# One expert tile fewer, and VectorE's scatter wait moved behind the copy of the transposed tile

### What does this kernel compute?

```python
xt = layernorm(x).reshape(T, d)                # T = 4096, d = 128
logits = xt @ Wg                               # E = 8 experts
idx1, idx2 = the two largest logits            # gates by softmax, w1 and w2 from them
C = 2 * K * T // e                             # K = 2: 2048 places for each expert
xe = zeros(e, C, d); xe[idx1, pos1] += xt; xe[idx2, pos2] += xt
h = gelu(einsum('ecd,edf->ecf', xe, W1) + b1)  # F = 512
ye = einsum('ecf,efd->ecd', h, W2) + b2
out = ye[idx1, pos1] * w1 + ye[idx2, pos2] * w2
x = x + tanh(g_ffn) * out
```

### Which lines change?

The number of tiles goes from 72 to K * T // P + E - 1 = 71, the most that 8192 rows in eight experts can fill. 71 is not a multiple of four, so a last group of three is written out on every engine behind the loops. In VectorE's `early`, the copy of the transposed tile to `xtT` now stands ahead of the copy of the row numbers to `dest`, and so ahead of its two waits, for the load of the tile and for the scatter of four tiles ago.

```diff
-    NT = 72
-    assert NT % 4 == 0 and NT * P > K * T + (E - 1) * (P - 1) and S == P and D == P
+    NT = K * T // P + E - 1
+    NI, NV = NT // 4, NT % 4
+    assert NV == 3 and NT * P > K * T + (E - 1) * (P - 1) and S == P and D == P
...
-            def turn(i, v, ahead):
+            def turn(i, v, end=4 + 2):
                 for part, k in ((early, 2), (front, 1), (back, 0)):
-                    if v + k < 4 or ahead:
+                    if v + k < end:
                         part(i + (v + k) // 4, (v + k) % 4)
...
-            with eng.Fori(1, NI - 1) as i:
+            with eng.Fori(1, NI) as i:
                 for v in range(4):
-                    turn(i, v, True)
-            for v in range(4):
-                turn(NI - 1, v, False)
+                    turn(i, v)
+            for v in range(NV):
+                turn(NI, v, NV)
...
-            with sp.Fori(1, NT // 4) as i:
+            with sp.Fori(1, NI) as i:
                 for v in range(4):
                     load_tile(i, v)
+            for v in range(NV):
+                load_tile(NI, v)
...
             for v in range(4):
-                sp.wait_ge(y_out[v], 16 * (NT // 4))
+                sp.wait_ge(y_out[v], 16 * (NI + (v < NV)))
...
+            def scatter_tile(i, v):
+
+                wait_alone(pool, y_ready[v], i)
+                nc.gpsimd.indirect_dma_start(y_dram, bass.IndirectOffsetOnAxis(ap=dest[:, v, :], axis=0), y_s[:, v, :],
+                                             None, bounds_check=last_row, oob_is_err=False).then_inc(y_out[v], 16)
+
+            with pool.Fori(1, NI + 1) as i:
                 for v in range(4):
...
+                    scatter_tile(i, v)
+            for v in range(NV):
+                scatter_tile(NI + 1, v)
...
-            with act.Fori(1, NT // 4) as i:
+            with act.Fori(1, NI) as i:
                 for v in range(4):
                     gelu(i, v)
+            for v in range(NV):
+                gelu(NI, v)
...
                 V.tensor_copy(ex_cur[:, v, :], ex_sb[:, bass.ds(e, 1), :].rearrange("p e f -> p (e f)")).then_inc(ex_ready, 1)
+                dve.wait_ge(xt_psum, t + 1)
+                V.tensor_copy(xtT[:, v % 2, :], X_BANK[v % 2][:, 0:P]).then_inc(xtT_ready, 1)
                 wait(dve, xt_loaded[v], i * 16 + 16)
                 wait(dve, y_out[v], i * 16)
                 V.tensor_copy(dest[:, v, :], xt[:, v, D:D + 1].bitcast(U32)).then_inc(dest_ready, 1)
-                dve.wait_ge(xt_psum, t + 1)
-                V.tensor_copy(xtT[:, v % 2, :], X_BANK[v % 2][:, 0:P]).then_inc(xtT_ready, 1)
```

More of the change, by code:

```diff
@@ L290, in tiles @@
         def tiles(eng, early, front, back):
-            NI = NT // 4
-            def turn(i, v, ahead):
+            def turn(i, v, end=4 + 2):
                 for part, k in ((early, 2), (front, 1), (back, 0)):
-                    if v + k < 4 or ahead:
+                    if v + k < end:
                         part(i + (v + k) // 4, (v + k) % 4)
@@ L302, in tiles @@
             for v in range(4):
-                turn(0, v, True)
-            with eng.Fori(1, NI - 1) as i:
+                turn(0, v)
+            with eng.Fori(1, NI) as i:
                 for v in range(4):
-                    turn(i, v, True)
-            for v in range(4):
-                turn(NI - 1, v, False)
+                    turn(i, v)
+            for v in range(NV):
+                turn(NI, v, NV)
         block = es.enter_context(nc.Block())
@@ L468, in _ @@
             last_row = pool.snap(K * T - 1)
-            with pool.Fori(1, NT // 4 + 1) as i:
+            def scatter_tile(i, v):
[3 more added lines that the diff above has]
+            with pool.Fori(1, NI + 1) as i:
                 for v in range(4):
-                    wait_alone(pool, y_ready[v], i)
-                    nc.gpsimd.indirect_dma_start(y_dram, bass.IndirectOffsetOnAxis(ap=dest[:, v, :], axis=0), y_s[:, v, :],
-                                                 None, bounds_check=last_row, oob_is_err=False).then_inc(y_out[v], 16)
+                    scatter_tile(i, v)
+            for v in range(NV):
+                scatter_tile(NI + 1, v)
             for k in range(NC):
```

### What did one profiled run look like?

The page is one execution under the profiler, slowest core; times in us unless marked ns, Lnnn a source line. Parts: engine busy times, 40 slices in busy tenths (PEclk is TensorE's granted clock), DMA queues, the critical chain, the costliest instruction groups (busy, mean ns, idle before and its releaser), DMA issues.

```text
span 395.3 us, 13832 instructions
## 1 busy us (share of the span) xinstructions
PE 313.9 (79%) x4010; PEld 254.6 (64%) x4011; DVE 273.1 (69%) x1088; ACT 223.6 (57%) x660; POOL 222.0 (56%) x368
## 2 busy tenths in 40 slices
PE   1689899999999999876305899999999998999200
PEld 0345666666666666655204899999999998999200
DVE  3868999999999999965662454554555545545296
ACT  2368887778777778753012455555555554555140
POOL 2523467777777787777730455554555545545262
PEclk9989999999999999999555999999999999999855
DMA  7953322222221200101132121221222221221296
GB/s 197 302 156 109 109 95 81 84 82 83 77 72 68 75 30 30 36 28 37 49 81 47 49 60 55 60 66 60 63 60 62 54 67 51 63 60 35 78 356 204
DMA packets 40333, 33.91 MB, mean 86 GB/s; under 512 B 5047, under 2 KB 33113, under 8 KB 40289
## 3 DMA queue, kind: packets, MB, share of 16 engines
q1 hardware_dynamic: 35360, 24.65, 21.5%
q0 software_dynamic: 4352, 8.43, 6.1%
q10 hardware_dynamic: 576, 0.26, 0.3%
HBM read 18.02 MB, written 15.83 MB: 86 GB/s over the span
## 4 chain that ended last, share of the span: by engine, by line
PE 36%; POOL 19%; DMA 13%; issue 12%; DVE 7%; ACT 3%; SPq 1%; POOLq 0%; DVEq 0%; ACTq 0%
PE main_scores L680 12%; PE main_scores L694 11%; POOL expert_rows L430 11%; DMA choice_rows<-y_s,dest 9%; PE main_scores L613 3%; POOL rstd L457 3%; PE mixed L654 2%; POOL x_all L437 2%; DVE x_all L903 2%; DVE x_all L907 2%; POOL rstd L450 1%; POOL values L446 1%; DMA yc<-choice_rows 1%; PE max_scores L671 1%; PE mixed L628 1%
## 5 line engine op out<-in xcount | busy, mean ns | idle before, releaser
L472 POOL DMA_INDIRECT choice_rows<-y_s,dest x72 | 80.1, 1112 | 88.7 <-DVE y_s L884 76.5
L537 ACT ACTIVATE hT<-main_scores,ex_cur 128x128 f32<-128x128 f32 x288 | 82.3, 369 | 77.7 <-PE main_scores L680 69.9
L680 PE MATMUL main_scores<-xtT,ex_cur 128*128 128x128 f32 x576 | 81.6, 285 | 2.9 <-DVE xtT L879 2.0
L762 DVE TENSOR_REDUCE negmax<-max_scores 128x8 bf16<-128x1024 f32 x64 | 77.7, 1214 | 6.1 <-PE max_scores L581 5.9
L694 PE MATMUL main_scores<-w_sb,hT 128*128 x576 | 80.3, 282 | 0.4 <-ACT hT L537 0.4
L680 PEld LDWEIGHTS main_scores<-xtT,ex_cur 128*128 128x128 f32 x576 | 71.1, 194 | 9.2 <-DVE xtT L879 7.4
L430 POOL DMA_INDIRECT expert_rows<-xrow,slot_i x64 | 64.2, 1003 | 16.8 <-issue 16.1
L874 DVE COPY ex_cur<-ex_sb 128x644 f32 x72 | 35.8, 498 | 51.6 <-issue 36.8
L694 PEld LDWEIGHTS main_scores<-w_sb,hT 128*128 128x128 f32 x576 | 69.8, 191 | 1.8 <-issue 0.6
L519 ACT ACTIVATE probs<-main_scores 128x1024 f32<-128x1024 f32 x64 | 62.0, 1021 | 8.0 <-issue 5.0
L613 PE MATMUL main_scores<-qT,kT 32*128 32x512 f32 x256 | 37.8, 656 | 4.9 <-ACT mT L495 4.4
(11 more groups left out here) (132 smaller groups left out, 482.0 us busy)
## 6 DMA issues: line engine op xcount, KB each, us to landing
xt<-expert_rows SPq DMA_DIRECT2D x72, 64.5 KB, 1.8
choice_rows<-zeros SPq DMA_DIRECT2D x16, 256.0 KB, 2.2
yc<-choice_rows SPq DMA_DIRECT2D x16, 256.0 KB, 5.7
ex_sb<-in_L_ffn_W_dram SPq DMA_DIRECT2D x4, 512.0 KB, 4.4
w_sb<-in_L_ffn_W_dram SPq DMA_DIRECT2D x4, 512.0 KB, 4.8
out_dram<-x_all SPq DMA_DIRECT2D x8, 256.0 KB, 3.4
x_all<-in_x_dram SPq DMA_DIRECT2D x5, 384.0 KB, 5.8
ctx_all<-in_ctx_dram SPq DMA_DIRECT2D x5, 384.0 KB, 6.1
```

The source lines that it names most:

```text
L472: nc.gpsimd.indirect_dma_start(y_dram, bass.IndirectOffsetOnAxis(ap=dest[:, v, :], axis=0), y_s[:, v, :], None, bounds_check=last_row, oob ...
L537: last = nc.scalar.activation(hT[:, v % 2, c, :], H_BANK[v % 2][:, c * P:c * P + P], ACT.Gelu, bias=ex_cur[:, v, FF + D + c:FF + D + c + 1])
L680: last = nc.tensor.matmul(H_BANK[v % 2][:, c * P:c * P + P], ex_cur[:, v, c * P:c * P + P], xtT[:, v % 2, :], start=True, stop=True)
L762: V.tensor_reduce(negmax[:, m % 3, 2 * h:2 * h + 2, 0:J], S_ALL[:, :].rearrange("p (g j k) -> p g j k", g=2, j=J), AX.X, ALU.max, negate=T ...
```

### How fast was the old version?

| | before |
|---|---|
| time, median of 3 runs | 398.5 us (396.56 to 400.17) |
| profiled execution's own time | 397.14 us |
| span of its profile | 395.3 us |
| PE busy | 313.9 us (79%) |
| VectorE (DVE) busy | 273.1 us (69%) |
| ScalarE (ACT) busy | 223.6 us (57%) |
| GpSimd (POOL) busy | 222.0 us (56%) |
| mean bandwidth | 86 GB/s |

### Faster or slower?

The edit saved 2.5% of the run time.

The changed kernel takes 388.27 us (median of 10 runs, 387.09 to 389.67), the kernel before, beside it, 398.3 us (396.4 to 400.17). The ratio is 0.9753, 95% interval 0.973 to 0.9776. The profiled execution took 388.82 us, with a span of 386.7 us.

A forecast was written before the change was run, and what follows sets the result against it. The prediction took TensorE, with almost no idle time in the tile loop, as the bound. From 398.5 us it took 2.1 us for the tile and 6 us for the order: 390.4, say 390.5 us, range 386 to 395.5 us.

The forecast's parts named there:

- Step one: In VectorE's tile loop, the scatter wait delays the transposed copy, and TensorE's weight loads wait 7.4 us for that copy.
- Step two: In the tile loop, the new order gains 6 of the 7.4 us that TensorE's weight loads wait.
- Step three: After the change, most of a late scatter is absorbed: TensorE needs the bias add only two tiles later; some returns.
- Step four: The tile left out is worth one step of the tile loop, 2.1 us.
- The way to end slower: Bias add behind scatter wait holds TensorE every second tile, 0.15 us more per tile, 407 us; slower by over 1%: 0.04.

### Why was the prediction right?

The forecast was 390.5 us with 386 to 395.5 us; measured were 388.27 us. The gain was 10.0 us where 8.1 us had been summed up (2.1 us for the tile and 6 us for the order), so one term was too small: the order's.

**The main cause.** VectorE copied the row numbers only after the scatter of four tiles ago had landed, and the copy of the transposed tile, for which TensorE waits, stood behind that in VectorE's program. Nothing in the data ties the two together. With the order alone changed and 72 tiles kept, the kernel took 389.98 us instead of 398.31 us, a gain of 8.3 us. With everything changed but the scatter wait put back ahead of the transposed copy, it took 394.75 us instead of 388.27 us: 6.5 of the 8.3 us hang on the place of that wait. The last 1.9 us (396.61 us with the old order and 71 tiles, less 394.75 us) came when the row-number copy too went behind the transposed copy. A cause for that share is only argued: in the timeline before, a released row-number copy started 0.10 us ahead of the transposed copy behind it (226.14 and 226.25 us), and in some 20 tiles TensorE's weight loads stood behind that pair; 20 times 0.10 us is 2 us. The listed waits of the weight loads don't bear this out: they are 6.8 us with the old order and 7.0 us with only the scatter wait put back.

**Step one, the scatter wait delays TensorE: held.** In a stretch of the chain of waits before, from 240 to 262 us, the order of events can be followed piece by piece (start, length, what):

```profile
252.12 0.30 DVE y_s L884
...
253.25 2.39 DMA choice_rows<-y_s,dest
...
255.69 0.04 issue
255.73 0.06 DVE dest L877
...
255.84 0.30 DVE xtT L879
...
256.18 1.16 PE main_scores L680 x8
```

The bias add is done at 252.42 us, the scatter's DMA takes 2.39 us from its start at 253.25 us, and within 0.6 us of its landing the row-number copy, the transposed copy and the matmuls follow one another. The piece then repeats, at 261.73 us with 2.36 us. On such a transfer, the Trainium skill, in "DMA: Bandwidth & Descriptors", in its section on the anatomy of one DMA on the GpSimd path, gives a fixed cost of about 2 us, most of it the receipt of the write in the target memory. The trace before is near that size, with a median of 2.4 us from issue to landing, but it doesn't split it.

**Step two, the size of the gain from the order: too small.** The prediction took 6 of the 7.4 us that the page listed as weight loads waiting for the transposed copy. With the order alone changed the kernel gained 8.3 us, more than the whole list, and the term that was mis-sized is this one. The listed wait fell by 5.5 us, from 7.4 to 1.9 us, while the 71 steps from the first to the last output matmul became 8.0 us shorter, 151.1 to 143.2 us. So some 2.5 us were gained where no wait is listed.

Sorting the steps by their place in a round of four tiles shows where. These are medians of the time from the start of one tile's output matmuls to the next, in us, over tiles 4 to 67, which the loop does. The first step is the one from a round's first tile to its second:

| step | before | order alone | changed kernel | changed kernel, scatter wait put back ahead |
|---|---|---|---|---|
| first | 2.06 | 1.99 | 1.99 | 1.99 |
| second | 1.97 | 1.91 | 1.91 | 1.97 |
| third | 2.22 | 1.93 | 1.93 | 2.21 |
| fourth, over the jump back to the loop's start | 2.23 | 2.21 | 2.21 | 2.24 |

The third step is 0.29 us shorter, and there the wait is listed: in 17 of the 18 third steps before, 5.2 us in all. The first and second steps are 0.07 and 0.06 us shorter, though a wait is listed in only two of those 36; 18 times 0.13 us is 2.3 us, about what the list lacks. With the scatter wait put back the second and the third step are as long as before and the first stays short, so the first step's share goes with the place of the row-number copy. A third step (288.79 to 290.96 us), a fourth, a first and a second one before:

```profile
288.79 1.06 PE L694 MATMUL main_scores<-w_sb,hT 128*128 x8
...
289.62 0.29 DVE L879 COPY xtT<-max_scores 128x128 f32<-128x128 f32 x1
...
289.96 0.97 PEld L680 LDWEIGHTS main_scores<-xtT,ex_cur 128*128 128x128 f32 x8 [0.24 <-DVE xtT L879]
...
290.96 1.13 PE L694 MATMUL main_scores<-w_sb,hT 128*128 x8
...
293.20 1.15 PE L694 MATMUL main_scores<-w_sb,hT 128*128 x8
...
293.96 0.28 DVE L879 COPY xtT<-max_scores 128x128 f32<-128x128 f32 x1
...
294.30 1.15 PE L680 MATMUL main_scores<-xtT,ex_cur 128*128 128x128 f32 x8
...
295.29 1.13 PE L694 MATMUL main_scores<-w_sb,hT 128*128 x8
...
297.25 1.06 PE L694 MATMUL main_scores<-w_sb,hT 128*128 x8
```

In the third step the weight loads start 0.05 us after the transposed copy ends. In the first (293.20 to 295.29 us) the copy ends at 294.24 us, 0.06 us before the hidden layer, and no idle time is put down to it; the step takes 2.09 us all the same. The same four places in the changed kernel, of which the last begins at 291.56 us:

```profile
285.46 1.09 PE L704 MATMUL main_scores<-w_sb,hT 128*128 x8
...
287.38 1.12 PE L704 MATMUL main_scores<-w_sb,hT 128*128 x8
...
289.56 1.15 PE L704 MATMUL main_scores<-w_sb,hT 128*128 x8
...
291.56 1.08 PE L704 MATMUL main_scores<-w_sb,hT 128*128 x8
```

The third step takes 1.92 us now, but the fourth still takes 2.18 us (2.24 us before). The two fourth steps without a jump back, into the loop and out of it, took 1.90 and 1.97 us in the changed kernel, 1.89 and 1.94 us with the order alone. As far as these few steps tell, the rest of the fourth step's length goes with the jump; what costs it there is not shown. The prediction also named 0.15 us lost in each step against the quickest of 1.96 us (295.29 to 297.25 us in the lines above). As a measure of the gain that would have been too much, 71 times 0.15 us or 10.7 us, since the fourth steps kept nearly all of their loss.

**Step three, a late scatter is absorbed, less some that comes back: held.** The prediction left 1.4 of the 7.4 us standing for bias adds that would now be late and would make later scatters late. Of the listed wait, 1.9 us were left with the order alone and 1.0 us in the changed kernel. VectorE itself waits 3.1 and 1.7 us for scatters in these two, against 8.7 us before. Most waits were hidden, not only moved: the usual one before was about 0.3 us, and the transposed copy, 0.28 us long, now runs in that time. Where a small wait still shows, none is listed for TensorE:

```profile
226.38 0.15 DVE L889 COPY dest<-xt 128x1 uint32<-128x1 uint32 x1 [0.37 <-DMA choice_rows<-y_s,dest]
226.49 0.29 DVE L894 TENSOR_TENSOR y_s<-main_scores,ex_cur 128x128 f32<-128x128 f32 x1
...
227.13 1.15 PE L704 MATMUL main_scores<-w_sb,hT 128*128 x8
```

VectorE waited 0.37 us there, but the hidden layer's matmuls of that turn had begun at 226.12 us, ahead of it, the output matmuls followed them at 227.13 us, and neither row has idle time put down to VectorE.

**Step four, one tile fewer is one step of the loop: about right.** The forecast took 2.1 us. With 71 tiles and the old order the kernel took 396.61 us, 1.7 us less than before (0.9 to 2.3 us by the ratio's interval, which takes in the forecast), and between the order alone and the whole change, both with short steps, there are again 389.98 - 388.27 = 1.7 us. Nothing in the steps changed by the written-out last group: 2.138 us each against 2.129 us.

**The way to end slower did not occur.** It was said that the bias add, now behind the scatter wait, would hold TensorE in every second tile. In the changed kernel no wait of TensorE for that add is listed.

### What carries over to other kernels?

VectorE ran its program in the order written here, so each wait held everything behind it, whether the data tied them or not. For every wait on a slow transfer, look at the next instructions of that engine and ask who waits for each: what another engine needs at once goes ahead of the wait, and what is needed two tiles later goes behind it. To size such a gain, don't trust one total: the listed waits (7.4 us) were less than the 8.0 us that the loop gained from the order, and the steps against the quickest one (10.7 us) were more. Sort the steps by their place in the loop first, and leave out those that are long for another reason, as every fourth one was here.

### What was not expected of the hardware?

One scatter between 319 and 326 us starts late in each of the five profiles, whatever the order, and it is the same one each time: that of the 50th tile. It starts 2.1 us after its bias add has ended, where 0.8 us is usual (252.42 and 253.25 us above). In the kernel before GpSimd began it at 324.22 us after 2.20 us of idle time, though its bias add had ended at 322.10 us; in the changed kernel it is the one at 319.22 us, after 2.09 us, with the add finished at 317.11 us. This is what the changed kernel made of it:

```profile
319.22 1.07 POOL L474 DMA_INDIRECT choice_rows<-y_s,dest  x1 [2.09 <-DVE y_s L894]
...
321.71 0.15 DVE L889 COPY dest<-xt 128x1 uint32<-128x1 uint32 x1 [1.35 <-DMA choice_rows<-y_s,dest]
...
323.73 0.97 PEld L690 LDWEIGHTS main_scores<-xtT,ex_cur 128*128 128x128 f32 x8 [0.97 <-DVE xtT L886]
```

So the new order absorbed a wait of 0.37 us but not this one of 1.35 us: VectorE stands still, its next turn is late, and TensorE's weight loads still wait 0.97 us (1.19 us behind this scatter before). What held GpSimd for the 1.3 us more than usual is open; no run was made for it.
